# Latent attention: values and sums from one matmul pass, divided in token rows

## What was changed

The latent attention takes the line attention's path. `attend_ones` becomes `attend` for both: 8 instead of 16 matmuls in each round, into one bank whose rows hold eight values and eight sums per head. Then ScalarE copies that bank to SBUF (`sums_out`), TensorE turns it to token rows with four transposes (`turn_heads`), VectorE takes the reciprocal of 128x32 sums and multiplies (`divide_rows`), TensorE turns the quotient back with two transposes (`turn_divided`), ScalarE copies it to SBUF (`features_out`), and `attention_output` multiplies by `Wo`. The old `divide` (reciprocal of 128x256, product) goes. The product with `Wo` moves from bank 0 to bank 7, and with it go its waits for the projections ahead and the wait of `pack(r == 0)` for the residual sum; in the list of TensorE it moves from behind `key_scores(0)` to behind `pack(1)`. `sums_out` is first in ScalarE's list and `features_out` stands between the exponentials of rounds 0 and 1. The value tile `v_masked`, its memset, and the loaded `ones_head` go.

```diff
-        v_masked = sb("v_masked", [P, TILES, 4 * (P + DH)])
         v_ones = sb_over("v_ones", [P, TILES, 4 * HEAD_STEP], F32, "h_act")
...
-        out_of = [bank[6][:, 0:L], bank[6][:, 0:L], bank[7][:, L:], bank[0][:, 0:L], bank[6][:, 0:L]]
+        out_of = [bank[6][:, 0:L], bank[6][:, 0:L], bank[7][:, L:], bank[7][:, L:], bank[6][:, 0:L]]
...
-            pool.memset(v_masked[:, :, :], 0.0).then_inc(attention_setup, 1)
...
-                    out = (v_ones, v_masked)[att][:, t, :].rearrange("p (r x) -> p r x", r=4)[:, :, 0:P]
+                    out = v_ones[:, t, :].rearrange("p (r x) -> p r x", r=4)[:, :, 0:P]
...
-            def sums_out(b):
+            def sums_out(b, att=0):
+                b = att * B + b
                 act.wait_ge(av_done, 4 * b + 5)
                 act.wait_ge(heads_turned, b)
                 act.activation(heads_sb[:, :, :].rearrange("p a b -> p (a b)"), bank[6], ACT.Copy).then_inc(heads_out, 1)
 
-            def features_out(b):
+            def features_out(b, att=0):
+                b = att * B + b
                 act.wait_ge(o_turned, b + 1)
                 act.wait_ge(o_ready, B + b)
                 act.activation(ot[:, :], bank[7][:, 0:L], ACT.Copy).then_inc(ot_ready, 1)
...
-            pipelined(act, both(0, 1) + both(1, 1) + [pack_out_1(0), pack_out_1(1)] + both(2, 1)
+            pipelined(act, [(of_layer(sums_out, 1), 0)] + both(0, 1) + [(of_layer(features_out, 1), 0)] + both(1, 1) + [pack_out_1(0), pack_out_1(1)] + both(2, 1)
...
-            def divide(b, att=0):
-                n = att * B + b
-                dve.wait_ge(av_done, 4 * n + 5)
-                dve.reciprocal(sum_inv[:, :], bank[7][:, 0:L]).then_inc(inv_ready, 1)
-                dve.wait_ge(inv_ready, n + 1)
-                dve.wait_ge(o_ready, (att + 1) * B + b)
-                dve.tensor_tensor(ot[:, :], bank[6][:, 0:L], sum_inv[:, :], ALU.mult).then_inc(on_ready, 1)
-
-            def divide_rows(b):
+            def divide_rows(b, att=0):
+                b = att * B + b
                 turned = bank[7].rearrange("p (t h e) -> p t h e", t=TILES, h=H)
                 dve.wait_ge(heads_turned, b + 1)
                 dve.reciprocal(head_inv[:, :, :], turned[:, :, :, DH]).then_inc(inv_ready, 1)
...
-            pipelined(dve, [(of_layer(divide, 1), 0), (of_layer(residual, 3), 0), (bind(maxima, 0), 2),
+            pipelined(dve, [(of_layer(divide_rows, 1), 0), (of_layer(residual, 3), 0), (bind(maxima, 0), 2),
...
                 pe.wait_ge(lo_ready, n + 1)
-                if r == 0 and att == 1:
-                    pe.wait_ge(z_ready, 3 * B + b - 1)
                 if r == 3 and att == 1:
...
             def attend(b, r, att=0):
-                n = att * B + b
-                pe.wait_ge(masked, 4 * n + r + 1)
-                if r == 0:
-                    pe.wait_ge(vm_ready, n + 1)
-                    pe.wait_ge(on_ready, n)
-                for t, (c0, t0) in enumerate(((0, 0), (L, P))):
-                    for g in range(4):
-                        p = probs[:, r % 2, g, c0:c0 + L - t0]
-                        for out, v in ((bank[6], v_masked[:, t, r * P + 32 * g:r * P + 32 * g + 32]),
-                                       (bank[7], ones_head[:, r, :])):
-                            last = pe.matmul(out[32 * g:32 * g + 32, t0:L], v, p,
-                                             start=(r == 0 and t == 0), stop=(r == 3 and t == 1))
-                last.then_inc(av_done, 1)
-
-            def attend_ones(b, r):
+                b = att * B + b
                 pe.wait_ge(masked, 4 * b + r + 1)
                 if r == 0:
                     pe.wait_ge(vm_ready, b + 1)
...
-            def turn_heads(b):
+            def turn_heads(b, att=0):
+                if att == 0:
+                    pe.wait_ge(xt_ready, 2 * B + b)
+                    pe.wait_ge(ht_ready, b)
+                else:
+                    pe.wait_ge(z_ready, 3 * B + b)
+                b = att * B + b
                 pe.wait_ge(heads_out, b + 1)
...
-            def turn_divided(b):
+            def turn_divided(b, att=0):
+                b = att * B + b
                 pe.wait_ge(on_ready, b + 1)
...
             def attention_output(b, att=0):
-                pe.wait_ge(on_ready, att * B + b + 1)
-                pe.wait_ge(vrow_ready, att * B + upto(b + 3))
-                pe.wait_ge(lo_ready, B + upto(b + 3))
-                pe.matmul(bank[0][:, 0:L], w_att[:, D:2 * D], ot[:, :], start=True, stop=True).then_inc(o_ready, 1)
+                pe.wait_ge(ot_ready, att * B + b + 1)
+                pe.matmul(bank[7][:, L:], w_att[:, D:2 * D], ot[:, :], start=True, stop=True).then_inc(o_ready, 1)
...
             pe.wait_ge(ht_ready, B)
-            pipelined(pe, [key_scores_1(0), (of_layer(attention_output, 1), 0), key_scores_1(1), pack_1(0), attend_1(0),
-                           pack_1(1), key_scores_1(2), (of_layer(turn_sum, 3), 0), (bind(query_scores, 0), 2), attend_1(1),
+            pipelined(pe, [key_scores_1(0), (of_layer(turn_heads, 1), 0), key_scores_1(1), pack_1(0), (of_layer(turn_divided, 1), 0),
+                           attend_1(0), pack_1(1), (of_layer(attention_output, 1), 0), key_scores_1(2), (of_layer(turn_sum, 3), 0), (bind(query_scores, 0), 2), attend_1(1),
                            (bind(query_scores, 1), 2), pack_1(2), key_scores_1(3), (of_layer(turn_rows, 3), 0),
                            attend_1(2), (router_1, 0), (bind(query_scores, 2), 2), pack_1(3), (latent, 3),
                            (bind(query_scores, 3), 2), (from_latent, 3), attend_1(3), (turn_maxima, 2)], skip=2)
```

More of the change, by code:

```diff
@@ L93, in constant_columns @@
     c["future"] = np.where(np.arange(P)[None, :] > np.arange(P)[:, None], -1.0e30, 0.0)
[L94 to L97, removed]
     return {k: np.ascontiguousarray(v, dtype=np.float32) for k, v in c.items()}
@@ L283, in build @@
         probs = sb("probs", [P, 2, 4, 3 * P])
-        ones_head = sb("ones_head", [P, 4, 32])
-        sum_inv = sb("sum_inv", [P, L])
         heads_sb = sb_over("heads_sb", [P, 2, L], F32, "qt")
@@ L383, in _ @@
                 sp.dma_start(dst, src).then_inc(moe_loaded, 16)
[L384 to L388, removed]
+            for dst, src in ((w_line[:, :], d_wl), (w_att[:, :], d_watt), (w_kv[:, :], d_wkv)):
                 sp.dma_start(dst, src).then_inc(attention_loaded, 16)
@@ L456, in _ @@
             pipelined(pool, [(ln_scale, 0), (products, 3), (early_low_weights, 0)])
-            pool.wait_ge(attention_loaded, 4 * 16)
+            pool.wait_ge(attention_loaded, 3 * 16)
             pool.memset(xs[:, 0:1], 0.0).then_inc(attention_setup, 1)
             pool.memset(lines[:, :, :, :], 0.0).then_inc(attention_setup, 1)
-            pool.memset(v_masked[:, :, :], 0.0).then_inc(attention_setup, 1)
             pool.memset(max_split[:, :, :, :].bitcast(F32), 0.0).then_inc(attention_setup, 1)
@@ L465, in _ @@
             pool.tensor_copy(ident_bf[:, :], ident[:, :]).then_inc(attention_setup, 1)
-            pool.wait_ge(attention_setup, 5)
+            pool.wait_ge(attention_setup, 4)
             def keep_shared(b):
@@ L700, in both @@
                 return [(lambda b, pair=pair: probabilities(b, r, pair, att), 1) for pair in (0, 1)]
-            act.wait_ge(attention_setup, 5)
+            act.wait_ge(attention_setup, 4)
             pipelined(act, [(sums_out, 0)] + both(0) + [(line_inputs, 3), (features_out, 0)] + both(1) + [(high_parts, 2)]
@@ L1053, in _ @@
             pipelined(dve, units(0), PAIRS)
-            dve.wait_ge(attention_setup, 5)
+            dve.wait_ge(attention_setup, 4)
             def v_out_rows(b):
@@ L1521, in attend_ones @@
                 last.then_inc(av_done, 1)
-            def turn_heads(b):
+            def turn_heads(b, att=0):
[5 more added lines that the diff above has]
+                b = att * B + b
                 pe.wait_ge(heads_out, b + 1)
-                pe.wait_ge(xt_ready, 2 * B + b)
-                pe.wait_ge(ht_ready, b)
                 for t in range(TILES):
@@ L1544, in attention_output @@
             def attention_output(b, att=0):
-                pe.wait_ge(on_ready, att * B + b + 1)
-                pe.wait_ge(vrow_ready, att * B + upto(b + 3))
-                pe.wait_ge(lo_ready, B + upto(b + 3))
-                pe.matmul(bank[0][:, 0:L], w_att[:, D:2 * D], ot[:, :], start=True, stop=True).then_inc(o_ready, 1)
-            pe.wait_ge(attention_setup, 5)
+                pe.wait_ge(ot_ready, att * B + b + 1)
+                pe.matmul(bank[7][:, L:], w_att[:, D:2 * D], ot[:, :], start=True, stop=True).then_inc(o_ready, 1)
+            pe.wait_ge(attention_setup, 4)
             pipelined(pe, [(bind(key_scores, 0), 1), (turn_heads, 0), (line_project, 3), (bind(key_scores, 1), 1),
-                           (turn_divided, 0), (bind(attend_ones, 0), 1), (turn_lines, 2), (line_output, 0),
```

(15 more changed lines are left out.)

## The program it belongs to

```python
def _mla(h, Wq, Wdkv, Wuk, Wuv, Wo):
    B, S, D = h.shape
    hd = D // HEADS                                   # 8
    q = (h @ Wq).reshape(B, S, HEADS, hd)
    c = h @ Wdkv                                      # 64 latent features
    k = (c @ Wuk).reshape(B, S, HEADS, hd)
    v = (c @ Wuv).reshape(B, S, HEADS, hd)
    scores = jnp.einsum('bqhd,bkhd->bhqk', q, k) / jnp.sqrt(jnp.asarray(hd, h.dtype))
    causal = jnp.tril(jnp.ones((S, S), bool))
    scores = jnp.where(causal, scores, jnp.asarray(-1000000000.0, h.dtype))
    a = jax.nn.softmax(scores, axis=-1)
    out = jnp.einsum('bhqk,bkhd->bqhd', a, v).reshape(B, S, D)
    return out @ Wo
...
x = x + _mla(_rmsnorm(x, g1), Wq, Wdkv, Wuk, Wuv, Wo)
x = x + _moe(_rmsnorm(x, g2), gate_w, w1, w2)
```

## Baseline

| | us |
|---|---|
| time, median of 3 runs | 827.31 (825.74 to 828.08) |
| the profiled execution's own time | 820.52 |
| its span in the trace | 818.7 |
| TensorE matmul (PE) busy | 685.2 (84%) |
| VectorE (DVE) busy | 503.4 (61%) |
| ScalarE (ACT) busy | 374.8 (46%) |
| GpSimd (POOL) busy | 242.0 (30%) |
| mean granted TensorE clock, share of full speed | 0.935 |

### One profiled run, no edit

The page is one execution under the profiler, slowest core; times in us unless marked ns, Lnnn a source line. Parts: engine busy times, 40 slices in busy tenths (PEclk is TensorE's granted clock), DMA queues, the critical chain, the costliest instruction groups (busy, mean ns, idle before and its releaser), DMA issues.

```text
span 818.7 us, 14593 instructions
## 1 busy us (share of the span) xinstructions
PE 685.2 (84%) x5177; PEld 508.3 (62%) x5177; DVE 503.4 (61%) x1131; ACT 374.8 (46%) x602; POOL 242.0 (30%) x383
## 2 busy tenths in 40 slices
PE   2699999877899995578888878999989984799995
PEld 1688888666677773455565545556655552587773
DVE  1357767577578885646767362646445454479886
ACT  1112121433677672266557834454344532566662
POOL 5335342622000002245545422333342343000001
PEclk9999999989999997788779997999999997799998
DMA  7600000000000004100000000000000000000000
GB/s 271 244 1 1 0 0 1 1 1 1 1 0 1 1 1 152 54 2 1 0 0 0 2 1 2 1 2 2 0 0 0 1 1 1 1 1 13 8 14 19
DMA packets 6223, 16.41 MB, mean 20 GB/s; under 512 B 1360, under 2 KB 4256, under 8 KB 5024
## 3 DMA queue, kind: packets, MB, share of 16 engines
q1 hardware_dynamic: 4736, 7.98, 2.8%
q0 software_dynamic: 1440, 7.80, 2.7%
HBM read 14.80 MB, written 1.05 MB: 19 GB/s over the span
## 4 chain that ended last, share of the span: by engine, by line
issue 37%; PE 33%; DVE 20%; ACT 5%; POOL 3%; DVEq 0%; DMA 0%; ACTq 0%; POOLq 0%; SPq 0%
PE psum L1215 4%; PE psum L1467 3%; PE psum L1506 3%; PE psum L1591 2%; DVE head_max L1141 2%; PE psum L1468 2%; PE psum L1249 2%; PE psum L1518 2%; ACT probs L674 2%; PE psum L1594 2%; PE psum L1486 2%; DVE sum_inv L1117 2%; DVE reach L971 1%; DVE head_max L1140 1%; DVE line_a L1069 1%
## 5 line engine op out<-in xcount | busy, mean ns | idle before, releaser
L448 POOL TENSOR_TENSOR rstd<-var,half 128x2 f32<-128x2 f32 (+1 forms) x40 | 30.5, 763 | 343.6 <-DVE var L878 307.9
L515 POOL TENSOR_SCALAR_AFFINE_SELECT probs<-probs 128x512 f32<-128x512 f32 x128 | 82.0, 664 | 92.1 <-ACT probs L674 92.1
L674 ACT ACTIVATE probs<-psum 128x768 f32<-128x768 f32 x128 | 97.5, 810 | 16.5 <-PE psum L1491 14.1
L1026 DVE TENSOR_TENSOR h_gated<-h_act,psum 128x1024 f32<-128x1024 f32 x64 | 78.0, 1219 | 32.9 <-ACT h_act L638 18.0
L686 ACT ACTIVATE packs<-psum 128x512 fp32r<-128x512 f32 x64 | 38.1, 599 | 97.6 <-PE psum L1468 97.5
L1033 DVE TENSOR_TENSOR h_lo<-h_gated,h_hi 128x1024 fp32r<-128x1024 f32 x64 | 78.1, 1220 | 2.0 <-ACT h_hi L647 1.8
L647 ACT ACTIVATE h_hi<-h_gated 128x1024 fp32r<-128x1024 f32 x64 | 68.0, 1063 | 22.1 <-PE psum L1392 21.0
L1140 DVE TENSOR_REDUCE head_max<-psum 128x2 f32<-128x256 f32 x64 | 26.9, 421 | 62.7 <-PE psum L1594 62.6
L437 POOL TENSOR_TENSOR prod<-qt,kt 128x256 f32<-128x256 f32 (+8 forms) x72 | 47.9, 699 | 33.9 <-PE psum L1215 26.6
L1390 PE MATMUL psum<-h_hi,down_hi 128*128 128x512 f32 x128 | 51.7, 404 | 5.2 <-DVE h_lo L1033 5.2
L1467 PE MATMUL psum<-qk_hi,rep 128*128 128x256 f32 x128 | 47.1, 382 | 6.3 <-DVE qk_lo L1110 5.7
(11 more groups left out here) (265 smaller groups left out, 1567.4 us busy)
## 6 DMA issues: line engine op xcount, KB each, us to landing
rep<-d_const POOLq DMA_DIRECT2D x1, 2048.0 KB, 8.4
up_hi<-d_w POOLq DMA_DIRECT2D x2, 1024.0 KB, 7.5
down_hi<-d_w POOLq DMA_DIRECT2D x2, 1024.0 KB, 9.4
w_up<-d_w SPq DMA_DIRECT2D x1, 1280.0 KB, 9.2
w_down<-d_w SPq DMA_DIRECT2D x1, 1280.0 KB, 9.9
w_up<-d_w SPq DMA_DIRECT2D x1, 1024.0 KB, 4.8
w_down<-d_w SPq DMA_DIRECT2D x1, 1024.0 KB, 6.9
d_out<-xn SPq DMA_DIRECT2D x8, 128.0 KB, 1.8
```

The lines of the kernel that those rows point to most:

```text
L515: last = pool.affine_select(out=blocks, in_=blocks, compare_op=ALU.is_ge, fill=0.0, base=0, pattern=[[0, 4], [1, P]], channel_multiplier=-1)
L674: act.activation(probs[:, r % 2, 2 * pair:2 * pair + 2, :], psum[:, 2 + 2 * pair:4 + 2 * pair, 0:3 * P], ACT.Exp, scale=(LINE_SCALE, SCALE ...
L1026: dve.tensor_tensor(h_gated[:, u % 2, :, :], h_act[:, u % 2, :, :], bank[2 + u % 2][:, None, :].to_broadcast([P, HC, W]), ALU.mult).then_i ...
```

## Measured

Run time went up by 4.0%.

| | before | after |
|---|---|---|
| time, us (median) | 827.69 (825.74 to 828.85) | 860.08 (856.24 to 864.86) |
| the profiled execution's own time, us | 820.52 | 857.77 |
| its span, us | 818.7 | 855.9 |
| mean granted TensorE clock | 0.935 | 0.852 |

The kernel became slower: the ratio is 1.0397, 95% interval [1.0334, 1.0459].

What follows compares the result with a forecast made beforehand. TensorE was taken to bound the latent attention: 2.8 us removed less 1.05 added, about 1.75 us a sequence, 14 over eight, of which 13 were expected to come through, giving 814 us, range 806 to 822.

Steps and rivals of the forecast that it cites:

- TensorE sets the pace: Latent attention: one sequence takes 26.40 us, matmuls fill 24.18 of it at a granted clock of 0.94; VectorE 13.11, ScalarE 11.34.
- The removed work: Latent attention on TensorE: a round falls from 1.55 to 0.86 us, so four rounds give back about 2.8 us a sequence.
- 14 us net on TensorE: Over eight sequences: 2.8 us given back less 1.05 us of added transposes, about 1.75 us each.
- The relay: Added per sequence: four transposes, 0.66 us, and two, about 0.4, on TensorE; two copies, about 1 us, on ScalarE.
- The shorter reciprocal: VectorE: 1.76 us over 128x256 becomes 0.37 over 128x32, its list about 1.4 us shorter.
- Rounds 1 and 2 turn into waiting: Mid-turn, at VectorE's maxima and the copies ahead of the router: the shorter second and third rounds turn largely into waiting.
- The other gains: Steps placed between the new path's steps and no residual-sum wait for the first pack: roughly equal to the rounds' waiting.
- The way to a slower kernel that was named: ScalarE's copies delay the exponentials, TensorE waits about 2 us more per sequence than saved: near 843 us; slower 0.04.

## Looking back

### Why the prediction was wrong

**The main cause.** The change made the kernel 4% slower (860.08 us against 827.69) because TensorE's granted clock fell to half, 1.2 GHz, for long stretches of the latent attention, in every turn of its loop over the sequences. Over the window from 515 to 680 us its mean went from 0.98 to 0.72. Half of the matmuls over the probabilities had gone. In rounds 1 and 2 of the four in a turn (rounds 0 to 3) these had covered waits for VectorE's maxima and for ScalarE's copies ahead of the router. With zero-weight matmuls put back into those two rounds alone the kernel took 828.25 us at a clock of 0.97; with the same number of them in rounds 0 and 3 it took 854.38 at 0.82.

**TensorE sets the pace: right.** It was busy for 24.18 of 26.40 us in a turn before and for 28.52 of 31.17 in a turn after. That is also why the clock hit so hard.

**The removed work: right at full clock, not at the clock granted.** A round of the single pass took 0.79 us at full clock against 1.55 for the double one. At half clock it took 1.44, so the rounds that ran there saved 0.1 us and not the 0.7 forecast. The forecast of 14 us net on TensorE came from durations at full clock, and the clock was carried over from the trace before. This is the step that failed: the clock was taken as a given of the stage, while it depends on what the change takes away.

**The relay: about the forecast size.** The relay is the new way from the sums to the product with `Wo`: a copy, four transposes, a short division, two transposes, a copy. Its transposes had been put at 1.05 us in each of eight sequences, 8.4 us. With every removed pass replaced by a zero-weight one the kernel took 833.73 us, 0.72% [0.34%, 1.10%] or about 6 us more than before. That is a net figure, since the old wait for the quotient is gone in it too. The shorter reciprocal was forecast rightly, from 1.75 to 0.36 us each; little of that could come back, as TensorE had waited at most 0.77 us for each quotient but the last.

**Rounds 1 and 2 turn into waiting: right, but taken as harmless.** The prediction said that a shorter second and third round would mostly become waits, and gave the waits themselves no price. The trace after shows 0.64 + 0.25 + 0.84 us of waits there where 0.25 + 0.15 had been. From the start of round 1 to the router it took 7.06 us where it had taken 7.07, and the clock is at 0.50 from about 603 to 623 us, right behind. Taking the sums' matmuls out of just these two rounds of the old kernel, with no relay at all, made it slower: 838.03 us, ratio 1.0121 [1.0021, 1.0222]. Taking them out of the other two left it as it was: 823.88 us, 0.9971 [0.9926, 1.0016]. The first costs 1.2%, against 4.0% for the change, so rounds 1 and 2 alone do not seem to be all of it. Of the eight falls of the clock that the kernel after has between 540 and 665 us, three come at the start of a turn, behind a short round 3 and the transposes. With rounds 0 and 3 filled, or with rounds 1 and 2 filled, there is none of that kind in the stretch.

**The other gains were overstated.** The prediction let better placed steps and a dropped wait of the first pack make up for the rounds lost to waiting. With the clock restored by filling rounds 1 and 2, rounds 0 and 3 still single and the whole relay in place, the kernel ran at 1.0029 [0.9993, 1.0065]: no gain that can be measured. Rounds 1 and 2 gave nothing at full clock either (7.06 us for 7.07), so the whole change would have been worth about nothing there, and not 13 us. That last step is an estimate: no run had all rounds single and the clock up.

**The way to a slower kernel that was named was another one.** It had ScalarE's two copies hold up the exponentials. The kernel with rounds 1 and 2 filled has both copies in the same places and takes 828.25 us, and from 515 to 680 us its TensorE is idle for 10.7 us, against 15.6 in the kernel before, so that did not happen to an extent that matters.

In the trace after most falls of the clock come behind waits of under a microsecond each, with matmuls between them, and it goes up and down once or twice a turn. The Trainium skill describes such a case in "TensorE: Matmul & The Clock Gate", section "A second HAM failure mode: psum-queue depth-cycling": a kernel whose TensorE idles briefly and often between groups of matmuls sees its clock swing between the two levels. This case's trace agrees, with 0.50 and 1.00 in neighbouring windows.

The six transposes a turn stay in the kernels with all rounds filled and with rounds 1 and 2 filled, and the clock of both is 0.97, so the transposes alone are not what brought it down.

What stays open: whether the clock answers to the gaps themselves or to the matmul work that is missing in that stretch, since filling a round closes the gap and adds the work. Two readings speak against a simple rule by gaps. In the old kernel with rounds 0 and 3 thinned, TensorE waited 1.16 to 1.38 us for the quotient in six turns, and the clock fell behind two of them only. In the kernel after, it fell at 558 us behind 5 us in which TensorE had been busy for 4.80. Nor was it isolated why the clock, once down, stayed down for up to 27 us after the change and for about 7 us in the old kernel with thinned rounds 1 and 2.

### What to carry to other kernels

Matmuls that cover a wait on another engine can be worth keeping even when they do needless work: before taking them out, look up what TensorE would wait for in their place, and price the whole following stretch at half clock as one of the outcomes. After such a change read the granted clock by stage first; a TensorE that is fuller and slower with fewer matmuls may have lost its clock, and the rounds just ahead of the falls are the first place to try zero-weight matmuls. Here work taken out ahead of a wait gave nothing at best: in rounds 1 and 2 it cost the clock, and in rounds 0 and 3 of the old kernel it kept the clock and came back as a longer wait for the quotient (1.34 us where it had been 0.77).

### What the runs showed of the hardware

- The place of matmuls in a loop counted more than their number: 16 zero-weight matmuls a turn gave 828.25 us in rounds 1 and 2 and 854.38 us in rounds 0 and 3, at clocks of 0.97 and 0.82.
- A full row of TensorE did not bring the clock back quickly: from 603 to 623 us of the kernel after the row shows hardly any idle time at 0.50.
- A single wait of 1.34 us, with TensorE busy for 3.27 of 5 us, did not bring the clock down in the old kernel with rounds 0 and 3 thinned, while the clock of the kernel after fell behind 3.27 of 5 us made of three shorter waits, and once behind 4.80 of 5 us.
- Matmuls whose weights are all zeros held the clock as the real ones had: 0.97 with them, 0.98 in the kernel before.
- With round 2 alone filled one execution took 832.49 us and three took 858; what sets them apart is not shown.
